# Second attention: value path one head later, with a fourth probability buffer

## The edit

For the second attention alone, the transposes move from head n-2 to n-3, the sums over values (and the gating on VectorE) from n-3 to n-4, and the output projection from n-4 to n-5; the normalisations of the finished sequences move one turn later with them. The exponentials, the inverses and the normalisation of the probabilities stay in their turns. The probabilities have four buffers in place of three. For the first attention all numbers stay as they were. The copy of the Hadamard matrix on VectorE, which waits for its load (issued when the gated sums of 46 heads are done), moves from the first turn of the last sequence to the twelfth.

```diff
--- before.py
+++ after.py
@@ -88,6 +88,8 @@
     units = [("turned", g, i) for g, i in turned] + [("value", VG, i) for i in range(TPB)]
     NU = len(units)
     QLAG = 3 if gated else 2
+    LAG = 3 if gated else 2
+    NPROB = LAG + 1
     NSTEP = NU + QLAG
     PROJ_HEADS = 12 if gated else HQ - 1
     GATE_PAIRS = 10
@@ -151,7 +153,7 @@
         t_cos = sb("t_cos", [P, 2, 512])
         t_sin = sb("t_sin", [P, 2, 512])
         q_rot = sb("q_rot", [P, 3, 512])
-        prob = sb("prob", [P, 3, 384])
+        prob = sb("prob", [P, NPROB, 384])
         probT = sb("probT", [P, 2, 384])
         outT = sb("outT", [P, 2, T])
         nmx = sb("nmx", [P, 4, 2])
@@ -335,7 +337,7 @@
                         pe.wait_ge(probT_ready, n)
                     for s, to in enumerate((0, 2, 1)):
 
-                        m = pe.transpose(b_pT[:, to * P:(to + 1) * P], prob[:, n % 3, s * P:(s + 1) * P],
+                        m = pe.transpose(b_pT[:, to * P:(to + 1) * P], prob[:, n % NPROB, s * P:(s + 1) * P],
                                          ident[:, :])
                     m.then_inc(prob_turned, 1)
 
@@ -368,7 +370,7 @@
                     project(0, k)
                     for m in first_gates(k):
                         gates(m)
-                for n in range(NH + 5):
+                for n in range(NH + LAG + 3):
                     if n < NH:
                         scores(n)
                     for b in x_at(n):
@@ -378,18 +380,18 @@
                         project(b, k)
                     for m in gates_at(n)[:1]:
                         gates(m)
-                    if 2 <= n < NH + 2:
-                        turn_prob(n - 2)
-                    if 3 <= n < NH + 3:
-                        values(n - 3)
+                    if LAG <= n < NH + LAG:
+                        turn_prob(n - LAG)
+                    if LAG + 1 <= n < NH + LAG + 1:
+                        values(n - LAG - 1)
                     for b, k in late(n):
                         project(b, k)
                     for b in graph_at(n):
                         graph(b)
                     for m in gates_at(n)[1:]:
                         gates(m)
-                    if 4 <= n < NH + 4:
-                        output(n - 4)
+                    if LAG + 2 <= n < NH + LAG + 2:
+                        output(n - LAG - 2)
                     if gated and LAST <= n < NH:
                         dense.tensor(pe, n - LAST, proj_read)
 
@@ -454,10 +456,10 @@
 
                 def exps(n):
                     act.wait_ge(max_ready, n + 1)
-                    if n >= 3:
-                        act.wait_ge(prob_turned, n - 2)
+                    if n >= NPROB:
+                        act.wait_ge(prob_turned, n - NPROB + 1)
                     for i, (c0, c1) in enumerate(((0, P), (P, 3 * P))):
-                        m = act.activation(prob[:, n % 3, c0:c1], b_score[n % 2][:, c0:c1], ACT.Exp,
+                        m = act.activation(prob[:, n % NPROB, c0:c1], b_score[n % 2][:, c0:c1], ACT.Exp,
                                            bias=nmx[:, n % 4, i:i + 1], scale=-1.0,
                                            accum_out=rsum[:, n % 4, i:i + 1])
                     m.then_inc(exp_done, 1)
@@ -483,7 +485,7 @@
                     first = gateT[:, 0:m, :, :].rearrange("p m s t -> p (m s t)")
                     act.activation(first, first, ACT.Tanh, scale=0.5).then_inc(gate_ready, m)
                     act.preload_act_table_set("natural_log_exp_and_others")
-                for n in range(NH + 8):
+                for n in range(NH + LAG + 6):
                     for b in x_at(n):
                         high_part(b)
                     for b, k in early(n):
@@ -492,11 +494,12 @@
                         act.preload_act_table_set("exp_and_others")
                     for m in gates_at(n)[:1]:
                         gates(m)
-                    if 2 <= n < NH + 2:
-                        act.wait_ge(prob_turned, n - 1)
-                        if n >= 4:
-                            act.wait_ge(out_done, n - 3)
-                        act.activation(probT[:, n % 2, :], b_pT[:, 0:384], ACT.Copy).then_inc(probT_ready, 1)
+                    if LAG <= n < NH + LAG:
+                        a = n - LAG
+                        act.wait_ge(prob_turned, a + 1)
+                        if a >= 2:
+                            act.wait_ge(out_done, a - 1)
+                        act.activation(probT[:, a % 2, :], b_pT[:, 0:384], ACT.Copy).then_inc(probT_ready, 1)
                     if not gated and 3 <= n < NH + 3:
                         act.wait_ge(out_done, n - 2)
                         if n >= 5:
@@ -512,10 +515,10 @@
                         dense.scalar(act, n - LAST, projected)
                     if gates_at(n) and n % HQ == HQ - 1:
                         act.preload_act_table_set("natural_log_exp_and_others")
-                    if normed_at(n, 4):
-                        ln.rstd(act, (n - HQ - 4) // HQ)
-                    if gated and normed_at(n, 6):
-                        ln_graph.rstd(act, (n - HQ - 6) // HQ)
+                    if normed_at(n, LAG + 2):
+                        ln.rstd(act, (n - HQ - LAG - 2) // HQ)
+                    if gated and normed_at(n, LAG + 4):
+                        ln_graph.rstd(act, (n - HQ - LAG - 4) // HQ)
 
             @block.vector
             def _(dve):
@@ -617,9 +620,9 @@
                         ln_moe.sums(dve, z, bank[z][:, :].rearrange("p (i c) -> p i c", i=TPB), X, vown, moe_read, None)
                     if gated and k in (5, 7):
                         ln_moe.scale(dve, (k - 5) // 2, X)
-                for n in range(NH + 8):
-                    if normed_at(n, 4):
-                        b = (n - HQ - 4) // HQ
+                for n in range(NH + LAG + 6):
+                    if normed_at(n, LAG + 2):
+                        b = (n - HQ - LAG - 2) // HQ
                         dve.wait_ge(y_done, HQ * (b + 1))
                         if gated and b == 0:
                             dve.wait_ge(ln_moe.x_new, 2)
@@ -627,25 +630,25 @@
                             dve.wait_ge(ln_graph.x_new, b)
                         ln.sums(dve, b, b_y[:, :].rearrange("p (i c) -> p i c", i=TPB), X, vown, y_read,
                                 None if gated else w.bo)
-                    if normed_at(n, 5):
-                        ln.scale(dve, (n - HQ - 5) // HQ, X)
-                    if gated and normed_at(n, 6):
-
-                        b = (n - HQ - 6) // HQ
+                    if normed_at(n, LAG + 3):
+                        ln.scale(dve, (n - HQ - LAG - 3) // HQ, X)
+                    if gated and normed_at(n, LAG + 4):
+
+                        b = (n - HQ - LAG - 4) // HQ
                         Xb = X[:, TPB * b:TPB * (b + 1), :]
                         dve.wait_ge(ln.x_new, b + 1)
                         v = r_scaled.up(dve.tensor_scalar(Xb, Xb, w.two_minus_gamma, None, ALU.mult))
                         dve.wait_ge(r_scaled.sem, v)
                         ln_graph.sums(dve, b, w.graph[:, TPB * b:TPB * (b + 1), :], X, vown, None, None)
-                    if gated and normed_at(n, 7):
-                        ln_graph.scale(dve, (n - HQ - 7) // HQ, X)
+                    if gated and normed_at(n, LAG + 5):
+                        ln_graph.scale(dve, (n - HQ - LAG - 5) // HQ, X)
                     if n < NH:
                         maxima(n)
 
                     for b in x_at(n):
                         low_part(b)
-                    if gated and 3 <= n < NH + 3:
-                        a = n - 3
+                    if gated and LAG + 1 <= n < NH + LAG + 1:
+                        a = n - LAG - 1
                         dve.wait_ge(out_done, a + 1)
                         if a >= 2:
                             dve.wait_ge(y_done, a - 1)
@@ -697,7 +700,7 @@
                 def normalise(n):
                     pool.wait_ge(rinv_ready, n + 1)
                     for i, (c0, c1) in enumerate(((0, P), (P, 3 * P))):
-                        m = pool.tensor_scalar(prob[:, n % 3, c0:c1], prob[:, n % 3, c0:c1], rinv[:, n % 4, i:i + 1],
+                        m = pool.tensor_scalar(prob[:, n % NPROB, c0:c1], prob[:, n % NPROB, c0:c1], rinv[:, n % 4, i:i + 1],
                                                1.0, ALU.mult, ALU.mult)
                     m.then_inc(prob_ready, 1)
 
@@ -1705,7 +1708,7 @@
             act.activation(self.pair(self.down_h, z), self.bank[z % 2][:, :], ACT.Copy).then_inc(self.hi_ready, 1)
 
     def vector(self, dve, r):
-        if r == 0:
+        if r == 11:
             dve.wait_ge(self.had_loaded, 16)
             dve.tensor_copy(self.had_r, self.had).then_inc(self.had_ready, 1)
         if 2 <= r < 10:
```

## The computation

```python
def _L1_attn_ref(x, w_qkv, w_o, q_norm_w, q_norm_b, k_norm_w, k_norm_b):
    qkv = x @ w_qkv.T
    qg, k, v = jnp.split(qkv, [2 * H * D, 2 * H * D + KV * D], axis=-1)
    q, gate = jnp.split(qg, 2, axis=-1)
    ...
    q = _rope(_layernorm(q, q_norm_w, q_norm_b), cos, sin)
    k = _rope(_layernorm(k, k_norm_w, k_norm_b), cos, sin)
    ...
    scores = jnp.einsum('bhqd,bhkd->bhqk', q, k) / math.sqrt(D)
    scores = jnp.where(causal[None, None], scores, -jnp.inf)
    attn = jax.nn.softmax(scores, axis=-1)
    out = jnp.einsum('bhqk,bhkd->bhqd', attn, v)
    out = out.transpose(0, 2, 1, 3).reshape(B, S, H * D)
    out = out * jax.nn.sigmoid(gate)
    return out @ w_o.T

x = _layernorm(x + _L0_attn_ref(x, ...))       # first attention
x = _layernorm(x + _L0_xattn_ref(x, ctx, ctx)) # cross attention
x = _layernorm(x + _L0_ffn_ref(x, ...))        # experts
x = _layernorm(x + _L1_attn_ref(x, ...))       # second attention
x = _layernorm(x + _L1_xattn_ref(ctx, x, ...)) # graph
x = _layernorm(x + _L1_ffn_ref(x, ...))        # gated units with a Hadamard transform
```

## Where the time went without the edit

| | us |
|---|---|
| median of 3 runs | 1180.95 |
| lowest, highest | 1179.84, 1184.26 |
| the profiled execution's own time | 1182.51 |
| its span | 1180.7 |
| TensorE busy in the span | 1056.1 (89%) |
| VectorE busy | 716.5 (61%) |
| ScalarE busy | 536.5 (45%) |
| GpSimd busy | 502.8 (43%) |
| mean granted clock of TensorE | 0.969 of full speed |

### One profiled run, no edit

The page is one execution under the profiler, slowest core; times in us unless marked ns, Lnnn a source line. Parts: engine busy times, 40 slices in busy tenths (PEclk is TensorE's granted clock), DMA queues, the critical chain, the costliest instruction groups (busy, mean ns, idle before and its releaser), DMA issues. The chain is left out here.

```text
span 1180.7 us, 16557 instructions
## 1 busy us (share of the span) xinstructions
PE 1056.1 (89%) x5276; PEld 826.6 (70%) x5276; DVE 716.5 (61%) x1651; ACT 536.5 (45%) x1396; POOL 502.8 (43%) x582
## 2 busy tenths in 40 slices
PE   8779999999699996899999987779999998978995
PEld 3458888888555553677777765568877877866784
DVE  2687685845487874577787566646276276273434
ACT  3235555566366664222222333545555555544324
POOL 1445343423200101346877764668187186283000
PEclk9999999999799998999999998979999999999998
DMA  7000000000300000566341201000000002000001
GB/s 246 1 0 2 2 1 1 1 1 2 101 1 1 1 1 18 132 200 189 94 112 54 72 1 72 1 0 1 1 1 2 1 1 107 4 1 1 1 1 36
DMA packets 37454, 43.22 MB, mean 37 GB/s; under 512 B 20373, under 2 KB 31574, under 8 KB 36728
## 3 DMA queue, kind: packets, MB, share of 16 engines
q1 hardware_dynamic: 37368, 42.16, 12.0%
HBM read 40.98 MB, written 1.18 MB: 36 GB/s over the span
## 5 line engine op out<-in xcount | busy, mean ns | idle before, releaser
L700 POOL TENSOR_SCALAR L_prob<-L_prob,L_rinv 128x128 f32<-128x128 f32 (+1 forms) x256 | 110.0, 443 | 189.9 <-DVE L_rinv L601 189.0
L460 ACT ACTIVATE L_prob<-bank,L_nmx 128x128 f32<-128x128 f32 (+1 forms) x256 | 105.0, 419 | 27.8 <-DVE L_nmx L597 27.6
L276 PE MATMUL bank<-w_hi,L_xh 128*128 128x512 f32 x192 | 90.9, 474 | 18.0 <-DVE L_xl L524 12.4
L1076 ACT ACTIVATE M_silu<-bank 128x512 f32<-128x512 f32 x52 | 31.1, 598 | 161.7 <-PE bank L1047 161.7
L1095 POOL TENSOR_TENSOR M_silu_w<-M_silu,M_spread 128x512 f32<-128x512 f32 x48 | 65.5, 1365 | 67.8 <-issue 29.4
L695 POOL TENSOR_TENSOR L_q_rot<-L_t_cos,L_t_sin 128x512 f32<-128x512 f32 x40 | 51.2, 1280 | 97.7 <-DVEq L573 97.7
L499 ACT ACTIVATE L_probT<-bank 128x384 f32<-128x384 f32 x128 | 62.5, 488 | 65.7 <-PE bank L338 63.4
L928 DVE TENSOR_REDUCE X_mx<-bank 128x2 f32<-128x512 f32 x128 | 80.2, 682 | 19.6 <-PE bank L858 19.6
L338 PE MATMUL bank<-ident,L_prob 128*128 128x128 f32 x384 | 65.4, 280 | 25.9 <-POOL L_prob L700 25.9
L909 ACT ACTIVATE X_probT<-bank 128x512 f32<-128x512 f32 x128 | 68.2, 606 | 37.3 <-PE bank L867 37.1
L276 PE MATMUL bank<-w_lo,L_xh 128*128 128x512 f32 x192 | 78.8, 410 | 0.0
(11 more groups left out here) (305 smaller groups left out, 2903.9 us busy)
## 6 DMA issues: line engine op xcount, KB each, us to landing
M_spread<-comb_rows SPq DMA_DIRECT2D x16, 384.0 KB, 3.6
wA<-in_L_attn_w_qkv SPq DMA_DIRECT2D x4, 1280.0 KB, 11.6
M_spread<-comb_rows SPq DMA_DIRECT2D x16, 256.0 KB, 5.2
raw_g<-in_L_ffn_wg SPq DMA_DIRECT2D x16, 192.0 KB, 3.2
raw_u<-in_L_ffn_wu SPq DMA_DIRECT2D x16, 192.0 KB, 3.9
raw_d<-in_L_ffn_wd SPq DMA_DIRECT2D x8, 384.0 KB, 5.0
ffn_raw<-in_L_ffn_W SPq DMA_DIRECT2D x3, 1024.0 KB, 7.5
wA<-in_L_attn_Wq SPq DMA_DIRECT2D x4, 512.0 KB, 7.8
```

The lines of the kernel that those rows point to most:

```text
L276: m = pe.matmul(b_proj[u % 2][:, :], x[:, kc, i * P:(i + 1) * P], ww, start=(kc == 0 and z == 0), stop=(kc == KC - 1 and z == 2))
L460: m = act.activation(prob[:, n % 3, c0:c1], b_score[n % 2][:, c0:c1], ACT.Exp, bias=nmx[:, n % 4, i:i + 1], scale=-1.0, accum_out=rsum[:, ...
L700: m = pool.tensor_scalar(prob[:, n % 3, c0:c1], prob[:, n % 3, c0:c1], rinv[:, n % 4, i:i + 1], 1.0, ALU.mult, ALU.mult)
```

## Forecast, written ahead of the run

TensorE sets the second attention's pace, with 21.5 us of waits for GpSimd's normalised probabilities. Some 16 us go, 3 us return, the clock gives about 1: 14 us less, 1167 us, range 1161 to 1175.

## Timing with the edit

The kernel now needs 0.74% less time.

The changed kernel takes 1173.29 us (median of 6 runs, 1171.16 to 1176.73) against 1181.96 us of the kernel before (1179.84 to 1185.59). The ratio is 0.9926, 95% interval 0.9902 to 0.9950: about 8.7 us less, between 5.9 and 11.6. The profiled execution took 1176.73 us, its span is 1174.9 us.

A forecast was written before the change was run, and what follows sets the result against it.

The forecast's parts named there:

- the sum: Whole kernel: some 16 us of waits removed, 3 us coming back, about 1 us from the clock, 14 us gained.
- The loop: Second attention: gating, inverse, GpSimd scaling and transposes close a one-head loop; a head's slack removes some 16 of 21.5 us.
- the butterflies of the last sequence: Part of the wait stays there, as GpSimd, 33.63 of 40 us busy, nearly sets the pace; not sized separately.
- what comes back: Second attention on TensorE: some removed waits return as waits of the scores for the exponentials, say 3 us.
- The clock: TensorE's granted clock, 0.97 where it idled, should rise and give back about 1 us.
- The fourth buffer: Second attention's probabilities: a fourth buffer keeps the exponentials' wait where it was; no time counted.
- The drain: End of the second attention's stage: one turn more but no more work, counted as nothing.

## Review

### Why the prediction was right, and too large

Right: the time fell, to 1173.29 us, inside the range of 1161 to 1175 us. The gain was forecast as 14 us and measured as 8.7 (5.9 to 11.6). That the time fell inside the range is in part luck: the sum had too little removed and far too little coming back, and the two errors pull against each other.

**The main cause.** The kernel gained because TensorE's transposes no longer wait for the probabilities that GpSimd has just scaled, and the gain comes almost all from the last sequence, where no rotary products load GpSimd. From the scores of head 48 to those of head 63 the kernel before took 51.72 us, 8.1 of them TensorE idle, and the changed one 46.48, 3.0 of them idle. In the 48 heads ahead of them, whose rotary products GpSimd does, idle time was 22.1 us before the change and 22.3 after it. With the later path in the last sequence alone the kernel took 1174.57 us, a ratio of 0.9943 (0.9924 to 0.9962) to the kernel before, which overlaps the 0.9926 (0.9902 to 0.9950) of the full change. With the later path in the first three sequences alone the kernel was not faster but 0.35% slower, of which 4.0 us lie in the turns where that kernel takes the lag back.

**The loop, right.** The prediction said that gating, inverse, scaling and transposes form a loop one head long, and that a second head of slack would take most of the waits out of it. It did: 21.5 us of waits for the probabilities in 765 to 1070 us became 0.2. In the kernel before these transposes started 0.06 us after GpSimd ended; after the change they start at 1058.48 us while GpSimd still works until 1059.05. The prediction let 5.5 us of the wait stay, part of it for the butterflies of the last sequence, where it held that GpSimd nearly sets the pace. None of that stayed: in those 15 heads GpSimd had 38 us of work in 51.72 us before and in 46.48 after, less than TensorE's 43 to 44.

**The term that was mis-sized: what comes back.** The sum put 16 us of waits removed against 3 us returned. Counted from the scores of head 0 to those of head 63, so over the same heads, 21.8 us of waits for the probabilities went and 17.0 us of other idle time came: 10.9 us for the rotated queries, 2.6 us once for the gated sums behind a layer norm on VectorE, 2.4 us more for projection banks, and 1.1 us in small ones. The 4.8 us that are left, 1.4 us of gaps filled after head 63 and 1.7 us less busy time for the same matmuls are the 8.0 us by which the changed kernel's profile is shorter from head 0 to the last output projection (317.73 us against 325.72). The prediction looked for the new wait at the scores, where none shows, and never added up GpSimd's own work in the heads with projections. Each unit of rotary products there takes it three operations (1.28 us, 1.04 us and 1.28 us), each head 0.83 us of scaling, all in one queue. From the first to the last rotary product of sequence 3 GpSimd was busy for 41.91 of 45.50 us before the change, fuller than TensorE's 40.89, and waited for another engine once, for 1.20 us. After the change it waited for none, and the stretch took 44.50 us: it had no more to give. TensorE came to the last heads of the projections earlier and waited there, up to 2.35 us at a time, so that one head of the first sequence took 7.24 us that had taken 3.05. Counted from the first head, the changed kernel was 4.4 us ahead before that head and 0.2 us after it.

**That GpSimd is this limit was tested.** With 1.28 us less work for GpSimd in each of 30 units, and nothing added elsewhere, the changed kernel took 1155.92 us and the 10.9 us of waits for rotated queries that had come with the change were gone. The kernel before, relieved in the same way, went from 1180.50 to 1167.22 us, so this operation held both. Each rotated query also comes 1.28 us sooner without it, and these two kernels don't tell a shorter queue from a sooner result; that GpSimd waited for no other engine in the stretch above speaks for the queue. The Trainium skill, page "GPSIMD Engine Reference", section "Engine selection", sends elementwise work on a tile to VectorE and calls GpSimd about twice as slow for two inputs. The trace agrees where VectorE works alone: an addition of two 128x512 tiles, neither in PSUM, took 1.28 us on GpSimd and 0.69 us on VectorE. It does not show that moving the addition would pay: of the four other such additions on VectorE in the changed kernel, all beside GpSimd operations, three took 1.63 to 1.78 us.

```profile
722.68 0.69 DVE L562 TENSOR_TENSOR L_t_cos<-L_t_cos,L_t_sin 128x512 f32<-128x512 f32 x1
```

```profile
729.98 1.78 DVE L562 TENSOR_TENSOR L_t_cos<-L_t_cos,L_t_sin 128x512 f32<-128x512 f32 x1
```

**The first three sequences gave about nothing.** Three profiles with the old lag there have 263.28, 261.15 and 259.54 us from head 0 to head 48, three with the new lag 260.55, 258.94 and 260.62. The means differ by 1.3 us, less than kernels of equal lag differ among themselves, and with the new lag these 48 heads hold one head's transposes, sums and projection fewer. TensorE's idle time there was 22.1, 21.3 and 22.5 us with the old lag and 22.3, 22.1 and 22.6 us with the new one.

**The clock, open.** The prediction counted 1 us from a higher granted clock, on the ground that the clock was 0.97 where TensorE idled. Its own rows don't bear that out: the stretch with the most idle time, 7.6 of 40 us, had 1.00. The mean was 0.969 in both profiled executions. Over more executions it averaged 0.968 in the kernel before (46 of them, 0.960 to 0.974) and 0.9705 in the changed one (6, 0.968 to 0.975); a small gain of clock is thus possible, but it hardly stands out of the scatter. New gaps could cost clock as well: after the 2.35 us wait for the last rotated queries of sequence 3, TensorE ran at 0.50 of full speed (1.2 GHz) for about 3 us, and four output matmuls took 1.91 us instead of 1.03.

**The fourth buffer, wrong.** The prediction said that it keeps the exponentials' wait where it was. With three buffers the changed kernel took 1174.67 us, a ratio of 0.9944 (0.9922 to 0.9967), not told from the change. The exponentials stand behind a copy on ScalarE that waits for the same transposes.

**The drain and the moved copy, nothing.** From the last scores to the end of the last output projection both kernels take 10.7 us, as forecast: the one before waits there twice for probabilities, 0.79 and 0.64 us, and the new one does the work of the head that was put off without a gap. The copy of the Hadamard matrix, moved alone, gave a ratio of 1.0010 (0.9995 to 1.0026) and left the last sequence at 51.72 us.

### What to carry to other kernels

Before counting a removed wait as gain, add up each engine's own queue over the same stretch, and see what that queue itself waits for. An engine that is full and waits for nobody, as GpSimd was in the rotary heads, sets the length of the stretch: slack then only turns the wait for one of its results into a wait for another. An engine that is nearly as busy but waits for others, as GpSimd did in the last sequence, sets nothing, and there the slack paid. Cut the two kernels at the same heads and not at the same times when comparing waits, and split them by phase first; here 5.2 us of the gain lay in 15 heads of 64, and the same lag elsewhere bought about nothing. A buffer added beside a longer lag may be needless if the writer already stands in its queue behind the release of the old one.

### What the runs showed of the hardware

The same idle gap of TensorE is not always followed by the slow clock. In the changed kernel the gap before the last rotated queries of sequence 3 was 2.35 us, and the clock then fell to half:

```profile
907.72 0.66 PE L289 MATMUL bank<-ident,L_q_rot 128*128 128x128 f32 x4 [2.35 <-POOL L_q_rot L696]
...
909.89 1.91 PE L363 MATMUL bank<-P_wo,L_outT 128*128 128x256 f32 x4
```

```profile
908.70:911.60 2.90, 2.90 (x10) 2.34 (x10) 0.49 (x2) 1.49 (x6) 0.82 (x2) 0.50 0.00 0
```

With three buffers the same place had a gap of 2.34 us and full speed after it:

```profile
910.16 0.66 PE L289 MATMUL bank<-ident,L_q_rot 128*128 128x128 f32 x4 [2.34 <-POOL L_q_rot L696]
```

```profile
910.60:914.00 3.40, 3.40 (x23) 3.08 (x22) 1.03 (x4) 1.99 (x7) 1.13 (x3) 1.00 0.00 0
```

That head's period was 7.15 us in the one and 5.61 in the other, so one such event is worth 1.5 us. The executions of that kernel spread from 1168.79 to 1180.51 us; the fastest had a mean granted clock of 0.975 and the slowest 0.965, and over the 12 the time falls as the clock rises (correlation -0.94). That fits such events as the cause of the spread, but it was not tested, nor what decides whether one happens; a difference of 2 us between two profiles means nothing by itself.
